# Post-norm decoder layer on eight cores: Fourier transforms of the tokens over the full 256-token table instead of folded halves

## What was changed

The forward table grows from 128x256 to 128 x (2x256) values: it now holds all 256 tokens. VectorE no longer adds and subtracts the halves, neither of the context nor of the normed tokens. The context is rounded from its input tile, its rest is the input less the rounded part. The first norm on ScalarE runs twice for each tile of 128 tokens, once into a rounded copy (`x1_hl`) and once into `x1`; VectorE makes the rest from the two, by 128-token tile. TensorE's transform takes two token tiles, with 256 table columns in each matmul, in place of four products of 128 columns. Buffers move accordingly.

```diff
 def spectral_tables():
 
-    t = np.arange(P)[:, None]
+    t = np.arange(S)[:, None]
     j = np.arange(P // 2)[None, :]
-    forward = np.zeros((P, 2, 2, P // 2))
+    forward = np.zeros((S, 2, 2, P // 2))
     for parity in range(2):
         turn = 2 * np.pi * ((2 * j + parity) * t % S) / S
-        forward[:, parity, 0] = np.cos(turn)
-        forward[:, parity, 1] = -np.sin(turn)
-    forward[:, 0, 1, 0] = (-1.0) ** np.arange(P)
+        forward[:, 0, parity] = np.cos(turn)
+        forward[:, 1, parity] = -np.sin(turn)
+    forward[:, 1, 0, 0] = (-1.0) ** np.arange(S)
+    forward = forward.reshape(TT, P, S).transpose(1, 0, 2)
...
-                def keys_folded(b):
-                    act.wait_ge(s["ctx_folded"], 2 * b + 2)
+                def context_rounded(b):
+                    act.wait_ge(s[f"c_in{b}"], 16)
                     if b:
                         act.wait_ge(s["dk_made"], 2 * b)
-                    rounded(eo_k[:, 0], eo, s["eok_hi"])
+                    rounded(ctx_hl[:, 0], cin[b], s["ctx_hi"])
...
                 def first_norm(b):
                     act.wait_ge(s["r_nmr"], b + 1)
+                    if b:
+                        act.wait_ge(s["dq_made"], 2 * b)
                     for i in range(TT):
-                        nc.scalar.activation(x1[:, TT * b + i, :], z[:, i, :], ACT.Identity, bias=nmr[:, 3 * b + 1, i:i + 1],
-                                             scale=rstd[:, 3 * b + 1, i:i + 1]).then_inc(s["x1"], 1)
-
-                def queries_folded(b):
-                    act.wait_ge(s["x1_folded"], 2 * b + 2)
-                    if b:
-                        act.wait_ge(s["dq_made"], 2 * b)
-                    rounded(eo_q[:, 0], eo_x[b], s["eoq_hi"])
+                        for dst, done in ((x1_hl[:, 0, i, :], s["x1_hi"]), (x1[:, TT * b + i, :], s["x1"])):
+                            nc.scalar.activation(dst, z[:, i, :], ACT.Identity, bias=nmr[:, 3 * b + 1, i:i + 1],
+                                                 scale=rstd[:, 3 * b + 1, i:i + 1]).then_inc(done, 1)
...
-                keys_folded(0)
+                context_rounded(0)
...
-                keys_folded(1)
-                queries_folded(0)
...
-                queries_folded(1)
...
-                def transform(eo_x, banks, done, rest):
+                def transform(src, banks, done, rounded, rest):
                     for i in range(2):
-                        parts = []
-                        for c in range(2):
-                            for g in range(2):
-                                out = bank[banks[i]][:, c * S:(c + 1) * S].rearrange("p (r g j) -> p g r j", r=2, g=2)[:, g]
-                                parts.append((out, [(lambda k, c=c, g=g: eo_x[:, k, g, (2 * i + c) * P:(2 * i + c + 1) * P],
-                                                     lambda k, g=g: dft[:, k, g * P:(g + 1) * P].rearrange("p (r j) -> p r j", r=2))]))
-                        products(parts, STATIONARY_LAST, done, None, rest)
+                        products([(bank[banks[i]][:, c * S:(c + 1) * S],
+                                   [(lambda k, f=2 * i + c, tt=tt: src[:, k, tt, f * P:(f + 1) * P], lambda k, tt=tt: dft[:, k, tt, :])
+                                    for tt in range(TT)]) for c in range(2)], STATIONARY_LAST, done, rounded, rest)
 
                 def keys_transformed(b):
-                    pe.wait_ge(s["eok_hi"], b + 1)
                     if b:
                         pe.wait_ge(s["z"], 4)
                     else:
                         ready("dft")
-                    transform(eo_k, (5, 6), s["dk_made"], ("eok_lo", (b + 1,)))
+                    transform(ctx_hl, (5, 6), s["dk_made"], ("ctx_hi", (b + 1,)), ("ctx_lo", (b + 1,)))
 
                 def queries_transformed(b):
-                    pe.wait_ge(s["eoq_hi"], b + 1)
                     if b:
                         pe.wait_ge(s["fxk_lo"], 2 * b + 2)
                     else:
                         pe.wait_ge(s["kim"], 1)
                         pe.wait_ge(s["krx0"], 1)
-                    transform(eo_q, DQ[b], s["dq_made"], ("eoq_lo", (b + 1,)))
+                    transform(x1_hl, DQ[b], s["dq_made"], ("x1_hi", halves(2 * b)), ("x1_lo", halves(2 * b)))
...
-                def context_folded(b):
-
+                def context_rest(b):
                     dve.wait_ge(s[f"c_in{b}"], 16)
-                    for i, op in enumerate((ALU.add, ALU.subtract)):
-                        nc.vector.tensor_tensor(eo[:, i, :], cin[b][:, 0, :], cin[b][:, 1, :], op).then_inc(s["ctx_folded"], 1)
-
-                def context_rest(b):
-                    dve.wait_ge(s["eok_hi"], b + 1)
-                    if b:
-                        dve.wait_ge(s["dk_made"], 2 * b)
-                    minus(eo_k[:, 1], eo, eo_k[:, 0], s["eok_lo"])
-
-                def folded(b):
-                    dve.wait_ge(s["x1"], TT * (b + 1))
-                    if b:
-                        dve.wait_ge(s["eok_lo"], 2)
-                        dve.wait_ge(s["eok_hi"], 2)
-                    for i, op in enumerate((ALU.add, ALU.subtract)):
-                        nc.vector.tensor_tensor(eo_x[b][:, i, :], x1[:, TT * b, :], x1[:, TT * b + 1, :], op).then_inc(s["x1_folded"], 1)
-
-                def folded_rest(b):
-                    dve.wait_ge(s["eoq_hi"], b + 1)
-                    minus(eo_q[:, 1], eo_x[b], eo_q[:, 0], s["eoq_lo"])
+                    dve.wait_ge(s["ctx_hi"], b + 1)
+                    minus(ctx_hl[:, 1], cin[b], ctx_hl[:, 0], s["ctx_lo"])
+
+                def normed_rest(b):
+                    for i in range(TT):
+                        dve.wait_ge(s["x1_hi"], TT * b + i + 1)
+                        dve.wait_ge(s["x1"], TT * b + i + 1)
+                        minus(x1_hl[:, 1, i], x1[:, TT * b + i, :], x1_hl[:, 0, i], s["x1_lo"])
...
-                context_folded(0)
                 scanned(0)
...
-                dve.wait_ge(s["eok_lo"], 1)
-                context_folded(1)
-                folded(0)
                 context_rest(1)
-                folded_rest(0)
+                normed_rest(0)
                 summed(1)
                 moments(z, 3)
...
-                folded(1)
                 spectrum_rest(0)
-                folded_rest(1)
+                normed_rest(1)
```

More of the change, by code:

```diff
@@ L63, in spectral_tables @@
     inverse[0, 1] = (-1.0) ** np.arange(S) / S
-    return forward.reshape(P, 2 * P).astype(np.float32), inverse.reshape(P, 2 * S).astype(np.float32)
+    return forward.reshape(P, TT * S).astype(np.float32), inverse.reshape(P, 2 * S).astype(np.float32)
 def index_tables():
@@ L157, in build @@
         e1b_raw, e1b = at("e1b_raw", 10240, NE * EH), at("e1b", 10240, NE * EH, dt=F32R)
-        eo_q, cT = at("eo_q", 14336, 2, 2, D, dt=F32R), at("cT", 16384, 2, C, S, dt=F32R)
+        x1_hl, cT = at("x1_hl", 14336, 2, TT, D, dt=F32R), at("cT", 16384, 2, C, S, dt=F32R)
         e1a_raw, e1a, y = at("e1a_raw", 14336, NE * EH), at("e1a", 14336, NE * EH, dt=F32R), at("y", 14336, GT, D)
@@ L171, in build @@
         wv = at("wv", 25600, 2, C, D, dt=F32R)
-        prod, eo_x0, spec = at("prod", 29696, 4, D), at("eo_x0", 29696, 2, D), at("spec", 31744, 2, 2, D, dt=F32R)
+        prod, spec = at("prod", 29696, 4, D), at("spec", 31744, 2, 2, D, dt=F32R)
         dec_raw, dec_lo, dec_hi = at("dec_raw", 25600, HK, D), at("dec_lo", 25600, HK, D, dt=F32R), at("dec_hi", 29696, HK, D, dt=F32R)
         rows_raw, mats_raw = at("rows_raw", 31744, D), at("mats_raw", 32256, M_B1.stop)
-        dft, idft, eo = at("dft", 33792, 2, 2 * P, dt=F32R), at("idft", 34304, 2, 2 * S, dt=F32R), at("eo", 35328, 2, D)
+        dft, idft = at("dft", 33792, 2, TT, S, dt=F32R), at("idft", 34816, 2, 2 * S, dt=F32R)
         kr, krx, kim = at("kr", 36352, D), at("krx", 36864, D), at("kim", 37376, D)
@@ L182, in build @@
         eh, act2 = at("eh", 37888, 2, 2 * G, dt=F32R), at("act2", 39936, 2, 2 * G, dt=F32R)
-        eo_k, oN = at("eo_k", 41984, 2, 2, D, dt=F32R), at("oN", 41984, 2, C, S, dt=F32R)
+        ctx_hl, oN = at("ctx_hl", 41984, 2, TT, D, dt=F32R), at("oN", 41984, 2, C, S, dt=F32R)
         k1, k1r, sig = at("k1", 41984, G, dt=F32R), at("k1r", 42496, G, dt=F32R), at("sig", 43008, 2, G)
@@ L202, in build @@
             ("wv_raw", 25600 + C * D, D), ("wo_raw", 37888 + C * D, D)))
-        w2_raw, dft_raw, idft_raw = at("w2_raw", 6144 + D, D), at("dft_raw", 33792 + 2 * P, 2 * P), at("idft_raw", 34304 + 2 * S, 2 * S)
-        xin, cin, eo_x = (xin0, xin1), (cin0, cin1), (eo_x0, eo)
+        w2_raw, dft_raw, idft_raw = at("w2_raw", 6144 + D, D), at("dft_raw", 33792 + TT * S, TT, S), at("idft_raw", 34816 + 2 * S, 2 * S)
+        xin, cin = (xin0, xin1), (cin0, cin1)
         xb, z = xb_z[:, 0], xb_z[:, 1]
@@ L238, in build @@
             "xT_made xT_hi xT_lo cT_made cT_hi cT_lo xp_made u h h_hi h_lo out_made xb z zg r_nmr x1 "
```

(26 more changed lines are left out.)

## The program it belongs to

```python
x = _layernorm(x + _L0_attn_ref(x, ...))                    # x1 in the kernel
# _L0_xattn_ref(x, ctx, ctx, wq, wk, wv, wo):
Q = (queries @ wq).reshape(Bv, Lv, H, Dh).transpose(0, 2, 3, 1)
K = (keys @ wk).reshape(Bv, Lv, H, Dh).transpose(0, 2, 3, 1)
V = (values @ wv).reshape(Bv, Lv, H, Dh).transpose(0, 2, 3, 1)
corr = irfft(rfft(Q, axis=-1) * conj(rfft(K, axis=-1)), n=Lv, axis=-1)
top_vals, top_idx = top_k(corr, 5)
w = softmax(top_vals, axis=-1)
...
out = out + w[..., i, None] * rolled
x = _layernorm(x + out @ wo)
...
```

## The kernel as it stood

| what | value |
|---|---|
| time, median of 3 | 235.57 us (234.46 to 235.67) |
| the profiled execution, first to last instruction on its slowest core (core 6) | 233.4 us |
| spans of the eight cores | 228.8 to 233.4 us |
| TensorE matmul busy | 204.8 us (88%) |
| VectorE busy | 180.6 us (77%) |
| ScalarE busy | 116.7 us (50%) |
| GpSimd busy | 84.7 us (36%) |
| chain that ended last | TensorE 52%, VectorE 32%, issue 5%, DMA 4%, ScalarE 3% |
| ScalarE, rounding a 128x1024 tile of folded tokens | 1.06 us |
| VectorE, rest of a 128x1024 tile of folded tokens | 1.22 us |
| VectorE, rest of a 128x512 tile with nothing on GpSimd | 0.6 to 0.7 us |
| HBM read | 18.45 MB |

### Its profile

One profiled execution on the slowest core, in us unless ns is written; L12 is line 12 of the kernel. 1 busy time (PEld: TensorE's weight loads), 2 busy tenths in 40 slices (PEclk: granted clock), 3 DMA queues, 4 the chain that ended last, 5 costly groups with the idle time before them and its releaser, 6 DMA issues.

```text
span 233.4 us, 2876 instructions; the slowest of 8 cores (228.8 to 233.4 us)
## 1 busy us (share of the span) xinstructions
PE 204.8 (88%) x1053; PEld 172.7 (74%) x1053; DVE 180.6 (77%) x298; ACT 116.7 (50%) x186; POOL 84.7 (36%) x62
## 2 busy tenths in 40 slices
PE   6779978489994999997999996998999999999950
PEld 4648765389783988995978995895778887788850
DVE  2399998999569865989989499946789877434884
ACT  2567281334072430534538796458578773763221
POOL 1044586806329200890261764700006330001441
PEclk9999997965799558999679998899999999999996
DMA  6999970000019980899900000000000000000022
GB/s 156 234 287 196 331 249 6 0 1 3 0 27 374 189 133 0 183 227 218 350 20 1 3 0 0 0 3 0 0 0 6 0 0 0 0 3 0 1 90 90
DMA packets 12558, 19.71 MB, mean 84 GB/s; under 512 B 2688, under 2 KB 5056, under 8 KB 12544
## 3 DMA queue, kind: packets, MB, share of 16 engines
q1 hardware_dynamic: 12304, 19.40, 31.7%
q10 hardware_dynamic: 144, 0.10, 0.2%
q0 software_dynamic: 96, 0.03, 0.1%
HBM read 18.45 MB, written 1.05 MB: 84 GB/s over the span
## 4 chain that ended last, share of the span: by engine, by line
PE 52%; DVE 32%; issue 5%; DMA 4%; ACT 3%; POOL 1%; SPq 1%; POOLq 0%; DVEq 0%
PE bank L831 23%; PE bank L821 19%; PE bank L998 5%; DVE act L1233 5%; DMA cin<-in_ctx_dram 4%; PE bank L961 3%; DVE xb_z L1301 2%; DVE eo L1324 2%; DVE stat L1564 2%; DVE eo_x L1324 1%; DVE h L1276 1%; DVE eo L1310 1%; POOL rstd L425 1%; DVE fx L1233 1%; DVE stat L1257 1%
## 5 line engine op out<-in xcount | busy, mean ns | idle before, releaser
L1233 DVE TENSOR_TENSOR act<-sig,act 128x512 fp32r<-128x512 f32 (+1 forms) x11 | 16.4, 1508 | 8.8 <-ACT sig L721 8.7
L998 PE MATMUL bank<-gT,enc_hi 128*128 128x256 f32 (+1 forms) x104 | 19.5, 320 | 0.3 <-ACT gT L516 0.3
L507 POOL TENSOR_TENSOR acc<-acc,part_e 128x512 f32<-128x512 f32 x6 | 7.8, 1300 | 31.2 <-DVE part_e L1526 31.0
L425 POOL TENSOR_TENSOR rstd<-var,mhalf 128x1 f32<-128x1 f32 x8 | 6.6, 831 | 32.3 <-DVE var L1570 32.3
L998 PEld LDWEIGHTS bank<-gT,enc_hi 128*128 128x128 f32 x104 | 15.5, 197 | 1.6 <-DVE x L1398 0.6
L821 PE MATMUL bank<-wq,fx 128*128 128x512 f32 x48 | 15.2, 486 | 0.0
L516 ACT ACTIVATE fx<-bank 128x512 fp32r<-128x512 f32 x8 | 4.7, 594 | 20.4 <-PE bank L821 20.4
L821 PE MATMUL bank<-dft,eo_q 128*128 128x128 f32 x48 | 10.4, 410 | 4.6 <-ACT eo_q L516 4.6
L821 PEld LDWEIGHTS bank<-cT,wv 128*128 128x128 f32 x96 | 12.8, 205 | 2.0 <-issue 1.7
L821 PE MATMUL bank<-cT,wv 128*128 128x256 f32 x96 | 12.8, 295 | 1.3 <-POOL wv L434 1.3
L961 PE MATMUL bank<-wo,oN 128*128 128x512 f32 x48 | 13.9, 452 | 0.0
(11 more groups left out here) (242 smaller groups left out, 587.2 us busy)
## 6 DMA issues: line engine op xcount, KB each, us to landing
enc_raw<-in_L_ffn_enc_w_dram SPq DMA_DIRECT2D x2, 1024.0 KB, 6.2
e1a_raw<-in_L_ffn_e_w_dram SPq DMA_DIRECT2D x2, 1024.0 KB, 11.9
dec_raw<-in_L_ffn_dec_w_dram SPq DMA_DIRECT2D x2, 1024.0 KB, 16.9
cin<-in_ctx_dram SPq DMA_DIRECT2D x2, 512.0 KB, 12.3
wk_raw<-in_L_xattn_wk_dram SPq DMA_DIRECT2D x1, 1024.0 KB, 13.5
wv_raw<-in_L_xattn_wv_dram SPq DMA_DIRECT2D x1, 1024.0 KB, 18.2
wq_raw<-in_L_xattn_wq_dram SPq DMA_DIRECT2D x1, 1024.0 KB, 20.9
wo_raw<-in_L_xattn_wo_dram SPq DMA_DIRECT2D x1, 1024.0 KB, 16.8
```

The costliest lines, as they stand in the source:

```text
L425: nc.gpsimd.tensor_tensor(rstd2[:, k, i:i + 1], var2[:, k, i:i + 1], mhalf[:, 0:1], ALU.pow).then_inc(s["rstd2"], 1)
L507: nc.gpsimd.tensor_tensor(acc, acc, part_e[:, e % 2, :], ALU.add).then_inc(s["acc"], 1)
L998: mm = nc.tensor.matmul(enc_bank(k, tokens)[:, tokens], enc[i][:, c, here], gT[:, j, c, tokens], start=(i, j, c) == (0, 0, 0), stop=j == 1 ...
L1233: nc.vector.tensor_tensor(dst, a, b_, ALU.subtract).then_inc(done, 1)
```

## Measured

Run time went down by 3.6%.

The changed kernel takes 227.56 us (226.79 to 231.04), the kernel before in the same job 235.62 us: the ratio is 0.9638, with a 95% interval of 0.9591 to 0.9685. That is 8.1 us less, where 3.2 us less had been forecast; the time lies at the lower edge of the range. One of the four executions, the one of 231.04 us, was in a slower state in which the cores of one die run at a lower clock, and the ratios here leave such executions out.

What follows compares the result with a forecast made beforehand. The prediction took TensorE, with two waits before it, as the bound: 2.7 us gained less 0.3 lost gives minus 2.4, and a possible clock gain adds about 1 us; forecast 232.4 us, range 227.5 to 236.5.

Steps and rivals of the forecast that it cites:

- the fold of the tokens: VectorE after sequence 0's norm: folding context and tokens, 3.43 us for two tiles beside GpSimd, keeps TensorE waiting; it goes.
- the first wait: TensorE ahead of sequence 0's queries' transform: 4.6 us idle, to become about 2.4 us, moved to the rests.
- The end of the first transform: Queries' transform of sequence 0 on TensorE: to end near 50.3 us instead of 53.0, minus 2.7 us.
- the 0.4 us that the larger table was to cost: Early loading: the doubled table costs an estimated 0.4 us, about paid back by the missing context fold.
- wider matmuls cost little: TensorE's transforms: 24 matmuls of 256 columns took 3.10 us, and each transform has 24 as before.
- The clock's term: After the first wait: a shorter wait may keep the clock up, some 5 us more saved; chance 3 in 10.
- the 2.4 us for the waits: Sum for TensorE's two waits: 2.7 us gained at the first less 0.3 us lost at the second.
- the second wait: TensorE's 3.26 us wait ended by the spectrum's rest: fold goes, rest meets GpSimd; no gain, 0.3 us lost.
- The direct rounded write: First norm on ScalarE: writes its rounded tile first, so TensorE starts the transform near 43.3 us.

## Review

### Why the prediction was right in sign and too small in size

**The main cause.** The change made the kernel 3.6% faster (235.62 to 227.56 us), and the largest part of that, by the estimate below, is TensorE's clock. In the kernel before, the clock fell to 1.2 GHz in or right behind the wait ahead of the queries' transform and stayed there for 13.6 to 17.1 us on every core; in the changed kernel for 0 or 3.4 us. Most of its length went with the width of the matmuls that followed, 48 of 128 columns each. With 256 columns alone, the folding kept and waits of 4.6 to 6.1 us, the low stretch was 6.8 to 10.2 us, and the kernel took 230.24 us against 236.48, 6.2 us less. With the folding gone and 128 columns kept, which leaves half of the transform's products out, it was 10.2 to 13.7 us, and the kernel took 231.95 us, 4.5 us less, though TensorE waited only 2.4 to 3.5 us. The change, which does both, saves 8.1 us and not the 10.7 of the two added up. The shorter wait has a part in the clock too: counted from where TensorE takes up the transform, a low stretch of 13.3 us on average became 11.1 with the folding gone alone, and 4.8 with the 256 columns alone; in the changed kernel it was 0.8. And with 20 matmuls of 512 columns put into the wait of the kernel before, and nothing else changed, the clock didn't fall there on six of eight cores, and the kernel took 233.88 us, 2.6 us less.

How much of the 8.1 us is the clock can only be estimated. Over the whole run the clock was low for 45.0 us per core before and for 25.4 us after. 24 matmuls took 5.32 us at the low clock and 2.84 us at the full one, so a low microsecond costs at most about 0.47 us, and the 19.6 us at most 9 us. The same working gives at most 6 us of the 6.2 for the 256 columns alone (32.0 us low), and at most 2 us of the 4.5 for the folding gone alone (41.1 us low), where the shorter wait must give the rest. Why the low clock lasts longer beside narrow matmuls stays open.

**That the fold of the tokens lies on the path, and its loss shortens the first wait: right.** TensorE's wait ahead of the queries' transform of sequence 0 was put at 4.6 us before and at about 2.4 us after, moved from the rounded part to the rest. It fell from 4.58 to 2.10 us on the slowest cores, in that form: 8 matmuls at once, then the wait.

**The end of the first transform: the gain was under-sized.** It was put at 50.3 us, 2.7 us earlier; it came at 48.76, 4.3 us earlier. TensorE took up the transform 0.7 us before the forecast (42.56 against 43.3 us), and its first 8 matmuls and the wait took 3.2 us together, where about 4.1 (43.3 to 47.4 us) had been put; the 16 last took 2.99 us, partly at full clock, as forecast. The norm began 0.6 us earlier. That is less than the cores differ by: it began at 37.5 to 41.7 us before (mean 39.9) and at 37.3 to 40.8 after (mean 39.2). So the 0.4 us that the larger table was to cost ahead of it, about paid back by the missing fold of the context, can't be told from the runs; no loss shows.

**That wider matmuls cost little: true as a cost, and here the sum went wrong.** The prediction put the width at nothing and gave it no other effect. The cost is small: at full clock 24 matmuls take 3.04 us with 256 columns and 2.84 with 128; at half clock 5.49 against 5.32. What the sum left out is what the width changes at the clock: with 256 columns and the folding kept, and so with no shorter wait, the kernel took 6.2 us less. The kernel before ran its two transforms at half clock with TensorE shown busy 2.00 of every 2.00 us, and the clock didn't rise until the projection of 512 columns had run for 3.8 us. A sign of it stood in the trace before: a full busy column beside 0.50 from 48.1 to 61.7 us, and the earlier transform of the same shape, 24 matmuls in 2.79 us, at 1.00.

**The clock's term: mis-sized, and tied to the wrong thing in the main.** It was tied to the length of the wait, given 3 chances in 10 and 5 us, and about 1 us of it was put into the sum. Three tenths of 5 us are 1.5, and the forecast of 232.4 us holds only 0.8 of it beside the 2.4 us for the waits. The low stretch shrank on all eight cores, and the clock did not stay up on all of them: two still had 3.4 us. On the slowest cores the keys' transform went from 5.32 to 4.12 us and the wq projection from 7.47 to 5.64 us; from the end of the first transform to the end of that projection the changed kernel gained another 3.0 us (12.39 against 9.40), with the same instruction counts. Behind the second wait it happened again, which the prediction has no term for: the queries' transform of sequence 1 went from 5.21 to 3.94 us and its wq projection from 7.71 us to 6.14 from its first matmul to its last, 2.8 us more. The low stretch there was 8.1 us on average over the cores before and 3.8 after; with 256 columns and the folding kept it was 3.4, with 128 columns and no folding 8.5. At the start of the mixing of sequence 1 the changed kernel was 9.8 us ahead; 1.4 us was lost again by the end. What took those 1.4 us wasn't tested.

The Trainium skill, page "TensorE: Matmul & The Clock Gate", section "Part 1: The HAM clock gate (the "warmup" mystery)", says that the array has the two rates 1.2 and 2.4 GHz and that recent activity releases the higher one. The trace agrees on the two levels. A full busy column of the profile did not go with the higher one: with 128 columns and no folding, TensorE stood at 2.00 of 2.00 us busy and at 0.50 for ten microseconds.

**That the second wait gives nothing: right.** VectorE lost the fold of 5.64 us there, and the spectrum's rest slid into its place beside GpSimd's wo rest and took 5.22 us for two tiles, where a pair of the same size with GpSimd idle, at 45.04 us, took 1.28 us. TensorE waited 3.15 us instead of 3.26, and this stretch became 0.26 us longer, where 0.3 had been forecast. The Trainium skill, page "Trainium Architecture — The Big Picture", section "What this means for kernel authors", says that VectorE and GpSimd share a port pair under an exclusive lock; the trace agrees: in the chain of waits the first of the two rests takes 4.63 us and ends 0.56 us behind GpSimd's instruction.

**The direct rounded write: no part of the gain.** With it replaced by a copy behind the norm the kernel took 228.07 us, ratio 0.9639 beside 0.9638. TensorE then waited 0.4 us for the rounded tiles on five cores and not at all on three, and for the rests on all of them.

### What to carry to other kernels

Where the granted clock stands at 0.50 beside a full busy column, look at the width of the matmuls that run there, and not only at the wait before them: here 256 columns in place of 128, at the same count and nearly the same time per matmul, gave 2.6% (0.9735, 0.9657 to 0.9814). Arithmetic saved by making matmuls narrower at the same count saved 0.2 us in 24 of them here, so the folding on VectorE bought next to nothing. Work taken off VectorE where it runs beside GpSimd is worth only what does not slide into its place: here a fold of 5.64 us went and a rest of 5.22 us took its place; look at what stands next in its list and what the other engine does then.

### What the runs showed of the hardware that was not expected

- A low clock outlasts work that the profile shows as gapless. With TensorE busy 2.00 of 2.00 us in matmuls of 128 columns the clock stayed at 1.2 GHz for 10.2 to 13.7 us even behind waits of 2.4 to 3.5 us; with 256 columns and waits of 4.6 to 6.1 us, it was 6.8 to 10.2 us.
- Narrow matmuls alone don't bring the clock down: behind a wait filled with 20 matmuls of 512 columns, 48 of them ran at 1.00 on six of eight cores, the second 24 in 2.84 us.
- 24 matmuls of 128 and of 256 columns cost nearly the same at either clock: 2.84 and 3.04 us at full, 5.32 and 5.49 us at half.
- The same wait doesn't always bring the clock down: in the changed kernel, waits of 2.10, 2.12 and 2.13 us stood ahead of the same 16 matmuls on cores 4, 6 and 5, and of these three cores the clock fell, for 3.4 us, on core 4 alone.
